# Last tile of layer 3: transposing and mixing the un-normalised rows, and correcting for the mean afterwards

### What is the reference?

```python
def _layernorm(x, axis=-1, eps=1e-05):
    m = jnp.mean(x, axis=axis, keepdims=True)
    v = jnp.var(x, axis=axis, keepdims=True)
    return (x - m) / jnp.sqrt(v + eps)
...
    x = _layernorm(x + _L0_gnn_ref(x, adj, L0_gnn_weight), axis=-1)
    x = _layernorm(x + _L1_gnn_ref(x, adj), axis=-1)
    x = _layernorm(x + _L2_gnn_ref(x, adj, adj, L2_gnn_Wq, L2_gnn_bq, L2_gnn_Wk, L2_gnn_bk, L2_gnn_Wv, L2_gnn_bv), axis=-1)
    x = _layernorm(x + _L3_gnn_ref(x, adj, L3_gnn_Wks, L3_gnn_Wqs, L3_gnn_Wvs, L3_gnn_Wo), axis=-1)
    return x
```

### Which lines change?

For tile 15 alone, the un-normalised sum `ysum` is transposed and multiplied by `wvo_sb` (`last_rows`). One product with a matrix of ones gives the column sums of `wvo_sb` in all rows; ScalarE copies them with the sign turned. VectorE adds the row's mean times these sums to the product (`centred_mix`), and then multiplies by the row's reciprocal standard deviation and adds `xn` (`last_sum`). The sum of both halves of `wvo_sb` is made once by GpSimd, at the start of the stage. VectorE's layer-3 norm of tile 14 stands ahead of the layer-2 norm of tile 15, and GpSimd computes the scale of the former first (`mix_scale`). The transposes of tile 15's normalised rows, which only the general path reads, come after the mixing. GpSimd's loop over the tiles leaves the last two unrolled.

```diff
--- before.py
+++ after.py
@@ -247,6 +247,7 @@
         xT_out2 = bank[3][:, D:2 * D].rearrange("p (c q) -> p c q", c=DC)
         attended = bank[2][:, 0:D]
         mixed = bank[2][:, D:2 * D]
+        mix_sums_out, mix_sums = wide[:, 3, 0:D], qf[:, :, :].rearrange("p c q -> p (c q)")
         mixed_late = {TILES - 3: wide[:, 0, 0:D], TILES - 2: wide[:, 1, 0:D]}
 
         ident_in_sem, x_in = sem("ident_in"), [sem(f"x_in{k}") for k in range(2)]
@@ -570,23 +571,31 @@
             pool.wait_ge(w_in, 16 * len(later_weights))
             over_tiles(pool, step1, peel=4, tail=2)
 
+            def mix_scale(u):
+
+                pool.wait_ge(L2["mv3"], u + 1)
+                nc.gpsimd.tensor_tensor(veps3[:, :], mv3[:, 1:2], ln_eps, ALU.add).then_inc(L2["veps3"], 1)
+                pool.wait_ge(L2["veps3"], u + 1)
+                nc.gpsimd.tensor_tensor(rstd3[:, :], veps3[:, :], minus_half[:, 0:1], ALU.pow)\
+                    .then_inc(L2["rstd3"], 1)
+
             def step2(t, s):
+                last = isinstance(t, int) and t == TILES - 1
+                if last:
+                    mix_scale(t - 1)
                 if active(t, 0):
                     norm_scale(L2, t, s)
                     keep_rows(L2, t, s)
-                if active(t, 1):
-                    u = t - 1
-                    pool.wait_ge(L2["mv3"], u + 1)
-                    nc.gpsimd.tensor_tensor(veps3[:, :], mv3[:, 1:2], ln_eps, ALU.add)\
-                        .then_inc(L2["veps3"], 1)
-                    pool.wait_ge(L2["veps3"], u + 1)
-                    nc.gpsimd.tensor_tensor(rstd3[:, :], veps3[:, :], minus_half[:, 0:1], ALU.pow)\
-                        .then_inc(L2["rstd3"], 1)
+                if active(t, 1) and not last:
+                    mix_scale(t - 1)
                 if active(t, 0):
-                    pool.wait_ge(L2["xT"], t + 1)
-                    nc.gpsimd.tensor_copy(XT[:, :, tile_cols(t)], xT_tile[:, s, :, :]).then_inc(L2["xT_all"], 1)
-
-            over_tiles(pool, step2, lag=1)
+                    pool.wait_ge(L2["xT"], t + 3 if last else t + 1)
+                    nc.gpsimd.tensor_copy(XT[:, :, tile_cols(t)], xT_tile[:, 1 - s if last else s, :, :])\
+                        .then_inc(L2["xT_all"], 1)
+
+            pool.wait_ge(wvo_ready, DC)
+            nc.gpsimd.tensor_tensor(mix_sums, wvo_sb[:, 0, :], wvo_sb[:, 1, :], ALU.add).then_inc(wvo_ready, 1)
+            over_tiles(pool, step2, lag=1, tail=2)
 
             with pool.If(needed(pool)):
                 with pool.Fori(0, TILES) as t:
@@ -814,6 +823,13 @@
                     wait(act, L2["mixed"], u - 1)
                     wait(act, L2["xT_all"], u - 1)
                     nc.scalar.activation(xT_tile[:, s, :, :], xT_out2, ACT.Copy).then_inc(L2["xT"], 1)
+                    if isinstance(t, int) and t == TILES + 1:
+                        act.wait_ge(L2["xT_ps"], TILES + 1)
+                        nc.scalar.activation(mix_sums, mix_sums_out, ACT.Copy, scale=-1.0).then_inc(L2["xT"], 1)
+                        act.wait_ge(L2["xT_ps"], TILES + 2)
+                        act.wait_ge(L2["mixed"], TILES - 1)
+                        act.wait_ge(L2["xT_all"], TILES - 1)
+                        nc.scalar.activation(xT_tile[:, 1 - s, :, :], xT_out2, ACT.Copy).then_inc(L2["xT"], 1)
                 if active(t, 1) and not last:
                     weights_hi(t - 1, CHUNKS - 1)
                 if pair is not None:
@@ -1106,6 +1122,27 @@
                 own_instruction(dve, dve_held)
                 nc.vector.bn_aggr(mv3[:, :], stats3[:, :]).then_inc(L2["mv3"], 1)
 
+            def centred_mix(b):
+
+                dve.wait_ge(L2["mixed"], TILES)
+                dve.wait_ge(L2["xT"], TILES + 1)
+                dve.wait_ge(L2["mv"], TILES)
+                dve.wait_ge(L2["out"], TILES - 1)
+                nc.vector.scalar_tensor_tensor(y3[:, :], mix_sums, mv[:, b, 0:1], mixed, ALU.mult, ALU.add)\
+                    .then_inc(L2["y3"], 1)
+
+            def last_sum(b):
+
+                dve.wait_ge(L2["y3"], TILES)
+                dve.wait_ge(L2["xn"], TILES)
+                nc.vector.scalar_tensor_tensor(y3[:, :], y3[:, :], rstd[:, b, :], xn[:, b, :], ALU.mult, ALU.add)\
+                    .then_inc(L2["y3"], 1)
+                dve.wait_ge(L2["y3"], TILES + 1)
+                nc.vector.bn_stats(stats3[:, :], y3[:, :]).then_inc(L2["stats3"], 1)
+                dve.wait_ge(L2["stats3"], TILES)
+                own_instruction(dve, dve_held)
+                nc.vector.bn_aggr(mv3[:, :], stats3[:, :]).then_inc(L2["mv3"], 1)
+
             def layer3_norm(u, b):
                 dve.wait_ge(L2["rstd3"], u + 1)
                 wait(dve, L2[f"stored{b}"], (u - b) * 8)
@@ -1144,7 +1181,12 @@
                     layer3_sum(t - 3, 1 - s)
                     layer2_sum(t - 2, s)
                     statistics(L2, t - 2, s)
+                    layer3_norm(t - 3, 1 - s)
                     norm(L2, t - 2, s)
+                    centred_mix(s)
+                    return
+                if isinstance(t, int) and t == TILES + 2:
+                    last_sum(1 - s)
                     layer3_norm(t - 3, 1 - s)
                     return
                 if active(t, 2):
@@ -1510,7 +1552,7 @@
             def transpose_rows(u, b, queries_read):
 
                 pe.wait_ge(L2["xn"], u + 1)
-                wait(pe, L2["xT"], u)
+                wait(pe, L2["xT"], TILES if isinstance(u, int) and u == TILES - 1 else u)
                 pe.wait_ge(L2["q_lo"], queries_read)
                 for c in range(DC):
                     last = nc.tensor.transpose(xT_out2[:, c, :], xn[:, b, c * P:(c + 1) * P], ident[:, :])
@@ -1529,6 +1571,18 @@
                                             start=c == 0, stop=c == DC - 1)
                 last.then_inc(L2["mixed"], 1)
 
+            def last_rows(u, b):
+
+                pe.wait_ge(L2["y"], u + 1)
+                pe.wait_ge(L2["xT"], u)
+                for c in range(DC):
+                    last = nc.tensor.transpose(xT_out2[:, c, :], ysum[:, b, c * P:(c + 1) * P], ident[:, :])
+                last.then_inc(L2["xT_ps"], 1)
+                pe.wait_ge(wvo_ready, DC + 1)
+                nc.tensor.matmul(mix_sums_out, ones[:, :], mix_sums, start=True, stop=True).then_inc(L2["xT_ps"], 1)
+                mix(u, b)
+                transpose_rows(u, b, TILES)
+
             def score_chunk(t, s, q):
                 pe.wait_ge(L2["masked"], (t - 1) * CHUNKS + q + 1)
                 scores(t, s, q)
@@ -1550,6 +1604,9 @@
                     return
                 if isinstance(t, int) and t == TILES:
                     last_attends()
+                    return
+                if isinstance(t, int) and t == TILES + 1:
+                    last_rows(t - 2, s)
                     return
                 next_ready = isinstance(t, int) and t == TILES - 1
                 pair = next_pair(t, s)
```

### What does the profiler show before the change?

How to read it: one execution, slowest core, us unless ns; L and a number is a source line. 1 busy time by engine, 2 the same in 40 slices (tenths; PEclk the granted TensorE clock), 3 DMA queues, 4 the chain that set the end, 5 groups by cost and what they waited for, 6 DMA issues and landing times.

```text
span 505.2 us, 9440 instructions
## 1 busy us (share of the span) xinstructions
PE 479.3 (95%) x3254; PEld 443.7 (88%) x3254; DVE 344.4 (68%) x667; ACT 246.1 (49%) x369; POOL 133.2 (26%) x278
## 2 busy tenths in 40 slices
PE   2888999999999999999999999999999999999992
PEld 1788999999888999999979888999988999998891
DVE  2668988799898888898445566545566554566643
ACT  3567776768555665665434342333333333333230
POOL 1211211035155466556310111101111110111112
PEclk9999999999999999999999999999999999999997
DMA  8999999980336244334202220222222022222000
GB/s 284 367 391 387 381 387 394 417 339 1 108 143 249 94 158 166 114 138 166 84 0 84 86 95 16 79 94 93 93 93 71 29 87 93 93 93 95 12 10 25
DMA packets 27313, 77.20 MB, mean 153 GB/s; under 512 B 1936, under 2 KB 18576, under 8 KB 20368
## 3 DMA queue, kind: packets, MB, share of 16 engines
q1 hardware_dynamic: 26432, 75.12, 41.0%
q10 hardware_dynamic: 848, 1.64, 0.9%
HBM read 74.66 MB, written 2.10 MB: 152 GB/s over the span
## 4 chain that ended last, share of the span: by engine, by line
PE 87%; DMA 6%; DVE 2%; SPq 1%; issue 1%; ACT 1%; POOL 1%; POOLq 0%; DVEq 0%
PE psum L1344 13%; PE psum L1505 6%; PE psum L1506 6%; PE psum L1507 6%; PE psum L1404 6%; PE psum L1405 6%; PE psum L1406 6%; PE psum L1493 6%; DMA column_pairs<-adjT_dram 5%; PE psum L1279 3%; PE psum L1283 3%; PE psum L1281 3%; PE psum L1528 3%; PE psum L1342 2%; PE psum L1340 2%; PE psum L1341 2%
## 5 line engine op out<-in xcount | busy, mean ns | idle before, releaser
L801 ACT ACTIVATE part_hi<-psum 128x512 fp32r<-128x512 f32 x64 | 36.7, 597 | 87.1 <-PE psum L1493 86.6
L1505 PE MATMUL psum<-opA_hi,part_hi 128*128 128x256 f32 x256 | 75.6, 295 | 0.3 <-DVE ysum L1096 0.3
L1344 PE MATMUL psum<-X,incidences 128*128 128x256 f32 x320 | 74.7, 379 | 0.1
L1506 PE MATMUL psum<-opA_lo,part_hi 128*128 128x256 f32 x256 | 72.3, 283 | 0.0
L1507 PE MATMUL psum<-opA_hi,part_lo 128*128 128x256 f32 x256 | 72.3, 283 | 0.0
L1344 PEld LDWEIGHTS psum<-X,incidences 128*128 128x128 f32 x320 | 58.2, 190 | 7.0 <-ACT X L685 0.5
L1279 PE MATMUL psum<-opA_hi,keyT_hi 128*128 128x256 f32 x192 | 57.1, 298 | 4.3 <-DVE opA_lo L881 4.3
L1404 PE MATMUL psum<-keyT_hi,q_hi 128*128 128x512 f32 x128 | 54.4, 425 | 0.0
L1283 PE MATMUL psum<-opA_hi,keyT_lo 128*128 128x256 f32 x192 | 54.4, 283 | 0.0
L1281 PE MATMUL psum<-opA_lo,keyT_hi 128*128 128x256 f32 x192 | 54.3, 283 | 0.0
L1405 PE MATMUL psum<-keyT_lo,q_hi 128*128 128x512 f32 x128 | 50.4, 394 | 0.0
(11 more groups left out here) (192 smaller groups left out, 1190.5 us busy)
## 6 DMA issues: line engine op xcount, KB each, us to landing
raw<-adjT_dram SPq DMA_DIRECT2D x16, 1024.0 KB, 4.8
raw<-adj_dram SPq DMA_DIRECT2D x16, 1024.0 KB, 4.9
column_pairs<-adjT_dram SPq DMA_DIRECT2D x7, 1536.0 KB, 12.4
X<-adj_dram SPq DMA_DIRECT2D x8, 1024.0 KB, 12.2
incidences<-adj_dram SPq DMA_DIRECT2D x8, 1024.0 KB, 12.9
X<-adjT_dram SPq DMA_DIRECT2D x2, 1024.0 KB, 10.8
X<-x_dram SPq DMA_DIRECT2D x2, 1024.0 KB, 10.8
incidences<-adjT_dram SPq DMA_DIRECT2D x2, 1024.0 KB, 8.6
```

The lines of the kernel that those rows point to most:

```text
L1344: last = nc.tensor.matmul(acc_weighted[s], inc[s][:, j * P:(j + 1) * P], X[:, j, :], start=j == 0, stop=j == TILES - 1)
L1505: nc.tensor.matmul(attended, hi, opA_hi[:, j, :], start=j == 0, stop=False)
L1506: nc.tensor.matmul(attended, hi, opA_lo[:, j, :], start=False, stop=False)
```

### How long did it take before?

| | before |
|---|---|
| time, median of 3 runs | 507.78 us (507.24 to 508.72) |
| time of the profiled execution | 506.98 us |
| its span in the profile | 505.2 us |
| mean granted TensorE clock | 0.993 of full speed |
| busy: PE, DVE, ACT, POOL | 479.3 (95%), 344.4 (68%), 246.1 (49%), 133.2 (26%) us |

### Faster or slower?

Change in run time: -0.78%.

The changed kernel takes 504.03 us (median of 4 runs, 503.52 to 504.35) against 507.75 us before. The ratio is 0.9922, with a 95% interval of 0.9894 to 0.9951. In a second session it took 504.43 us (8 runs, 503.85 to 505.62) against 508.22 us (29 runs, 505.89 to 509.82), ratio 0.9943 (0.9922 to 0.9965). It is faster by 2.9 and 4.0 us by the two ratios and by 3.7 and 3.8 us by the medians. Forecast were 1.3 us.

A forecast was written before the change was run, and what follows sets the result against it. Tile 15's serial chain after the last attention product was taken to set the end: 2.17 us lead less 0.6 and 0.2 is 1.4 us at best, taken as 1.3 of 507.78, so 506.5 us, range 505.6 to 507.6.

The forecast's parts named there:

- The sum of the chain, 1.3 us: Tile 15's chain at the end: 2.17 - 0.6 - 0.2 = 1.4 us at best, taken as 1.3 us of 507.78.
- The lead of 2.17 us: Tile 15's transposes, copy and mixing products start 2.17 us earlier, no longer waiting for statistics, GpSimd power and norm.
- the extra VectorE pass of about 0.6 us: Behind tile 15's mixing, VectorE does two passes of about 0.48 us instead of one of 0.42: 0.6 us more.
- The 0.2 us for the column-sum product: Between transposes and first mixing product, the column-sum product falls into 0.47 us, delaying mixing by 0.2 us at most.
- The 0.1 us held back for semaphores and GpSimd's copy: New semaphores and the GpSimd copy beside VectorE lose some, so 1.3 us is taken instead of 1.4.
- The mixing products were taken at 1.30 us: Tile 15's two mixing products, behind transposes and copy, were entered at 1.30 us and start 2.17 us earlier.
- From the statistics (499.20 us) to the end nothing changes: The stretch from tile 15's last statistics at 499.20 us to the kernel's end stays the same: no gain or loss.
- Moving tile 14's norm and store forward only uses VectorE's idle time: Tile 14's norm and store moved forward add nothing to the sum, since tile 15's store ends last either way.
- The strongest way to the other side: Extra unrolled code: an instruction fetch stalls tile 15's chain for 2.9 us, giving 509.4 us; slower by over 0.3%: 0.07.

### Why was the prediction wrong?

The gain has the source that was forecast: the transposes and the mixing of tile 15 no longer wait for its norm. At equal, full clock this shortens the chain from the attention sum to the last norm by 1.54 us: 6.87 us in the old order with TensorE kept busy by useless products, 5.33 us in the changed kernel. But the total was 3.7 to 3.8 us at the medians, and the forecast of 1.3 us, with 505.6 us as the low end, had put two further gains at nothing. TensorE's clock now stays full through the mixing, which is 0.2 to 1.2 us of the chain, and the last store goes out ahead of the instruction packets that held it up, which is 0.9 us or more.

- **The sum of the chain, 1.3 us, was a little low.** The lead of 2.17 us (2.16 measured) and the extra VectorE pass of about 0.6 us (0.63) were right. The 0.2 us for the column-sum product was not needed: it ended at 494.59 us, while ScalarE's copy, which the mixing waits for, ended at 494.57 us. The 0.1 us held back for semaphores and GpSimd's copy was not lost either. The first trace showed 4.93 us from the sum to the last statistics before and 3.23 us after, 1.70 us.

- **The mixing products were taken at 1.30 us, before and after, as if that were their length. This is the step that failed first.** 1.30 us is what they took in one execution in which the clock fell to half during them. In the five profiles of the old order without the six useless products in the standstill, they took 1.30, 1.79, 2.07, 2.08 and 2.08 us, with the clock falling to 1.2 GHz at 495.9 to 499.2 us. In the changed kernel, where TensorE stands still for 0.8 us and not for 2.9 before the transposes, they took 1.13 us both times and the clock fell at 500.3 us or later. The chain follows them: in the old order 6.9 us at full clock, 7.8 to 8.1 us when the clock had fallen before or at the start of the mixing. With six useless products in the standstill and nothing else changed, the kernel before went from 508.28 to 506.22 us (ratio 0.9976, 0.9956 to 0.9995); not all of that is the clock, since the products also moved instruction packets. The Trainium skill, "TensorE: Matmul & The Clock Gate", Part 1, says that a gate passes only a part of the clock pulses, set by how busy the engine has been recently. With that the end of the kernel agrees: 1.13 us after a standstill of 0.8 us or less, 2.08 us for the same four instructions after one of 2.9. One fall does not show it: at 123.70 us in a profile of the kernel before the clock fell though TensorE had been busy for 3.00 of the 3.00 us from 120 to 123. The trace before had shown the fall at the end, granted clock 0.62 from 498 to 499 us, and I had read the clock nowhere.

- **"From the statistics (499.20 us) to the end nothing changes" was wrong.** The last store, 128 KB in both kernels, lands in 1.7 us in both profiles of the changed kernel, and in 2.3 to 3.9 us in all others. In the first profile before, all but nine of its packets were through by 502.67 us; the nine left start at 502.94 us, as an 8 KB instruction packet ends (502.64 to 502.95 us), and end at 503.38 us. In the second profile before it is a 16 KB packet, which ends at 505.33 us. In the changed kernel all its packets were through by 500.37 us and the next instruction packets came at 500.71 and 501.00 us. Those of 16 KB come with TensorE's jump over the general path at the end of its program. In all eleven profiles the jump begins 0.87 or 0.88 us behind the start of the last group that TensorE has to wait for; in the nine without the six useless products it takes 3.3 to 4.1 us, and the second 16 KB packet comes 0.7 us after its end. With TensorE's last transposes left out, which nobody on the path needs, the jump came 1.1 us sooner, its second packet came at 500.28 us, the store took 3.5 us, and the kernel took 505.67 us and not 504.43 (another session, and the intervals of the ratios overlap; the packets are what shows it). The Trainium skill, "DMA: Bandwidth & Descriptors", section "Queues, rings and completion order", says that a DMA engine takes turns between its queue rows a packet at a time. The nine packets that wait until an instruction packet is through agree with that. That the changed kernel's store falls in front of the fetch, by 0.3 to 0.7 us, was nobody's intent: this part of the gain is luck.

- **"Moving tile 14's norm and store forward only uses VectorE's idle time" was wrong in what it is for.** With the norm of tile 14 put back behind that of tile 15, the corrected product waits 1.9 us for the buffer `vf`, the chain is 7.16 us, and the kernel takes 506.89 us and not 504.43. The order alone, with the old mixing, gives nothing (508.02 against 508.22 us). It did not change my sum, because the change contains both; it is a condition of the gain.

- **The profile was taken as typical.** Its execution took 506.98 us, below the 507.24 us of the fastest timed run. Of 29 later runs of the same kernel, 12 lay from 505.9 to 506.9 us (median 506.46, mean clock mostly 0.993 or 0.994) and 17 from 508.1 to 509.8 us (median 508.48, mostly 0.986 or 0.987). The changed kernel's 504.43 us is 2.0 us below the first group and 4.1 below the second. An estimate from clock and span: a mean of 0.994 over 504 us leaves 6 us at half clock, so that the fall comes at about 498 us, when a mixing at full clock ends; a mean of 0.986 leaves 14 us, and even with 3.4 of them near 28 us the fall comes at about 496 us, ahead of it. By that the first group is the one whose mixing runs at full clock; no profile caught it. A range of 505.6 to 507.6 us around one profile's arithmetic was narrower than the kernel's own scatter.

- **The strongest way to the other side** was an instruction fetch that stalls the chain. No engine's chain was stalled by one: TensorE's jump took 3.4 us in the changed kernel, but when its work was done. Fetches did matter, through the DMA engines, and this change moved the store out of their way.

The parts add up: 1.54 us of chain at full clock, 0.2 to 1.2 us of clock in the chain, and 0.9 us or more at the store are 2.6 us to somewhat over 3.6 us, around the 2.9 to 4.0 us measured. How the last two share the rest is not settled, because the useless products moved instruction packets too (the last of 16 KB from 502.7 to 499.1 us) and the store then landed in 2.3 us. Also open is what puts the first 74 us of the changed kernel 0.5 us ahead in both of its profiles, and how often either kernel has a fall of the clock like the one that cost 1.46 us near 124 us.

### What carries over to other kernels?

At the end of a kernel, where one tile's chain is all that is left, read the granted clock beside every TensorE duration before using it in a sum: a chain in which TensorE stands still can pay twice, for the wait and for the slow products behind it. Shortening that wait with the next real work can be worth more than its own microseconds. Cheap useless products in it are a test of how much, if the records of instruction packets are compared too, since more instructions can move them. Look as well at what the last store shares its DMA engines with, here the fetches that come with a jump over code that is not run, and take two or three profiles of the kernel before when its times scatter more than the gain that is hoped for.

### What was not expected of the hardware?

- At the end of TensorE's program a jump over a path that is not taken took 3.3 to 4.1 us in nine profiles. It began 0.87 or 0.88 us behind the start of the last group that TensorE had to wait for, in all eleven. A 16 KB instruction packet started 1.02 to 1.21 us after the jump began and a second one 0.73 to 0.75 us after it ended. With twelve more matmul records ahead of it, from six useless products, the same jump took 0.44 us, and one packet followed, 0.95 us after its end. Two transposes that wait for nothing, put ahead of the jump, did not delay it.
- A store of 128 KB landed in 1.7 us clear of instruction packets, and in 2.3 to 3.9 us when its last nine packets started only as one of 8 or 16 KB ended.
- The clock fell at 498.24 us in the first profile although TensorE had been busy again for 1.02 us of the 1.5 us from 496.5 to 498. With a standstill of the same 2.94 us it fell at 497.03, 498.24 or 499.17 us, behind it, in three executions, and at 495.87 us, still inside it, in a fourth. The same chain so took from 7.03 to 8.10 us.
- Two instructions' worth of fp32 products, four matmul records of 128x256, take 1.13 us at 2.4 GHz and 2.08 us at 1.2 GHz behind the same wait.
